# Scatter stage: the number row of the one-hot comparisons is read from PSUM instead of SBUF

## The edit

One row of numbers 0 to 127, the same in every partition, is copied as f32 into the last 128 columns of PSUM (the end of bank 7, behind the scan coefficients). Both one-hot comparisons read it there, not the bf16 copy in SBUF. ScalarE writes a block's scan coefficients only after that block's one-hots, since they lie in the same bank.

```diff
+                iota_ps = psum[:, 8 * 512 - P:8 * 512]
...
                 def one_hot(h, c0):
                     nc.vector.tensor_tensor(
-                        lo1[h][:, :, :], iota_b[:, :].unsqueeze(1).broadcast_to([P, RT, P]),
+                        lo1[h][:, :, :], iota_ps.unsqueeze(1).broadcast_to([P, RT, P]),
                         lo_s[:, bass.ds(c0, RT)].unsqueeze(2).broadcast_to([P, RT, P]), ALU.is_equal)
                     nc.vector.tensor_tensor(
-                        hi1[h][:, :, :], iota_b[:, 0:NBE].unsqueeze(1).broadcast_to([P, RT, NBE]),
+                        hi1[h][:, :, :], iota_ps[:, 0:NBE].unsqueeze(1).broadcast_to([P, RT, NBE]),
                         hi_s[:, bass.ds(c0, RT)].unsqueeze(2).broadcast_to([P, RT, NBE]), ALU.is_equal
                     ).then_inc(hot, 1)
...
                 def _(act):
-                    act.wait_ge(prep, 5)
+                    act.wait_ge(prep, 6)
...
                             act.wait_ge(hc_ok, n)
                             act.wait_ge(scanned, n)
+                            act.wait_ge(hot, n)
                             nc.scalar.copy(cfd[:, :, 1:RT + 1],
                                            same_d[:, bass.ds(c0, RT)].unsqueeze(1).broadcast_to([P, DW, RT]))
...
                     p.link(nc.vector.memset(cfd[:, :, 0], 0.0))
+                    p.link(nc.vector.tensor_copy(iota_ps, iota_f[:, :]))
```

## The computation

```
gate = silu(edge_attr @ F1W + F1b) @ F2W + F2b
gate = gate + (emb[atom_z[src]] * (emb[atom_z[dst]] @ adapt)).sum(-1, keepdims=True)
cw   = where(distances < CUT, 0.5 * (cos(pi * distances / CUT) + 1.0), 0.0)
mj   = node_mult[dst]
msg  = gate * h[dst] * (cw * mj)[:, None]
agg  = segment_sum(msg, src, num_segments=N)
...                      # layers: segment_max, segment_sum over src
```

## The kernel as it stood

| what | value |
|---|---|
| measured time, median of 3 | 14420.36 us |
| the profiled execution's own time | 14382.77 us |
| its span | 14380.9 us |
| first and last indirect DMA of the scatter stage start at | 697.7 and 2809.8 us |
| in 300 us of that stage (1400 to 1700): POOL busy | 232.06 us |
| DVE busy | 218.93 us |
| ACT busy | 191.58 us |
| PE busy | 256.80 us |

### Profiler output for the unedited kernel

How to read it: one execution, slowest core, us unless ns; L and a number is a source line. 1 busy time by engine, 2 the same in 40 slices (tenths; PEclk the granted TensorE clock), 3 DMA queues, 4 the chain that set the end, 5 groups by cost and what they waited for, 6 DMA issues and landing times. The chain is left out here.

```text
span 14380.9 us, 86025 instructions
## 1 busy us (share of the span) xinstructions
PE 2558.5 (18%) x17725; PEld 1847.0 (13%) x17725; DVE 6924.8 (48%) x9974; ACT 4726.9 (33%) x5307; POOL 10024.2 (70%) x10181
## 2 busy tenths in 40 slices
PE   7688888600000000100000100000100000000000
PEld 3366666400000000100000100000100000000000
DVE  8677777698444444444444444444444444211112
ACT  7666666576222222222222222222222222111111
POOL 2277777644777776777776777776777776677776
PEclk9977777655555555555555555555555555555555
DMA  8033333486333333333333333333333333111111
GB/s 322 17 111 112 111 111 112 138 323 239 87 94 94 95 97 74 87 96 94 94 95 77 86 96 94 94 94 76 87 94 96 94 94 79 35 42 41 40 40 37
DMA packets 1412762, 1438.93 MB, mean 100 GB/s; under 512 B 1074228, under 2 KB 1158900, under 8 KB 1397988
## 3 DMA queue, kind: packets, MB, share of 16 engines
q1 hardware_dynamic: 1017094, 694.29, 17.8%
q0 software_dynamic: 347104, 503.20, 14.9%
q10 hardware_dynamic: 48510, 240.90, 4.1%
HBM read 925.19 MB, written 512.45 MB: 100 GB/s over the span
## 5 line engine op out<-in xcount | busy, mean ns | idle before, releaser
L1479 POOL DMA_INDIRECT arena<-node_rows,ea x6272 | 5943.1, 948 | 2037.1 <-issue 2002.5
L1566 DVE SCALAR_TENSOR_TENSOR arena<-ea,arena 128x1120 f32<-128x1120 f32 x224 | 299.4, 1337 | 3904.1 <-DMA arena<-node_rows,ea 3904.1
L900 POOL DMA_INDIRECT edge_rows_by_src<-rows_pl,pos_pl x1568 | 1635.9, 1043 | 512.2 <-issue 472.4
L1479 POOL DMA_INDIRECT arena<-source_rows,pair_i x1568 | 1479.5, 944 | 545.9 <-issue 500.0
L1617 DVE TENSOR_TENSOR_SCAN v<-banks,v 128x1421 f32<-128x1421 f32 (+1 forms) x280 | 869.7, 3106 | 1450.3 <-ACT v L1501 1442.6
L1713 PE MATMUL banks<-ident,vc 128*49 128x128 f32 x6 | 2.5, 422 | 8186.1 <-DVE diag L1729 8186.1
L1511 ACT ACTIVATE banks<-d 128x28 f32<-128x28 f32 x224 | 44.5, 198 | 4228.4 <-DVE d L1597 4228.4
L1713 PEld LDWEIGHTS banks<-ident,vc 128*49 128x49 f32 x6 | 0.9, 157 | 8187.7 <-issue 8187.7
L1523 ACT COPY so<-v 128x1372 f32<-128x1372 f32 (+1 forms) x280 | 760.0, 2714 | 181.4 <-DVE v L1617 181.4
L1572 DVE TENSOR_TENSOR_SCAN banks<-banks,qi 128x1392 f32<-128x1392 f32 x224 | 686.7, 3066 | 7.7
L1501 ACT COPY v<-arena 128x1344 f32<-128x1344 f32 x56 | 137.6, 2457 | 1317.1 <-DMA arena<-source_rows,pair_i 1317.1
(11 more groups left out here) (351 smaller groups left out, 12120.3 us busy)
## 6 DMA issues: line engine op xcount, KB each, us to landing
state_rows<-so ACTq DMA_DIRECT2D x336, 700.0 KB, 3.3
arena<-fill_rows SPq DMA_DIRECT2D x280, 672.0 KB, 11.5
ea<-edge_rows_by_src SPq DMA_DIRECT2D x224, 574.0 KB, 5.4
arena<-node_rows,ea POOLq DMA_INDIRECT x6272
er<-edge_rows_by_src SPq DMA_DIRECT2D x37, 2408.0 KB, 9.9
dst_fill_rows<-zeros_cn SPq DMA_DIRECT2D x56, 1134.0 KB
new_d_pl<-dst_fill_rows SPq DMA_DIRECT2D x196, 324.0 KB
arena<-edge_rows_by_src SPq DMA_DIRECT2D x19, 2408.0 KB, 9.8
```

The source lines that it names most:

```text
L900: nc.gpsimd.indirect_dma_start(out=wide, out_offset=bass.IndirectOffsetOnAxis(ap=pos[q][:, j:j + 1], axis=0), in_=rows[q][:, j, :], in_off ...
L1479: nc.gpsimd.indirect_dma_start(out=out, out_offset=None, in_=src, in_offset=bass.IndirectOffsetOnAxis(ap=idx, axis=0)).then_inc(m["g_lande ...
L1566: nc.vector.scalar_tensor_tensor(gh[:, :, 0:RBF], ea[h][:, :, 0:RBF], 0.1, gh[:, :, 0:RBF], ALU.mult, ALU.add).then_inc(m["rows_used"][h], 1)
```

## Forecast, written ahead of the run

GpSimd's 1568 indirect DMAs were taken to set the scatter stage's pace. Of 114 us excess, 40 us was left to the multiplication, leaving 75 us gain, all on the path: 14345 us, range 14300 to 14394.

## On the chip

Change in run time: -0.71%.

The kernel after takes 14318.26 us, the median of 4 runs (14316.35 to 14319.69), against 14421.62 us for the kernel before; the ratio is 0.9929, with a 95% interval of 0.9917 to 0.9941. The change saves 103 us.

What follows compares the result with a forecast made beforehand.

Steps and rivals of the forecast that it cites:

- GpSimd sets the pace: Scatter stage: GpSimd's 1568 indirect DMAs, 1043 ns each, bound it; 472.4 of 512.2 us idle is issue, hardly any waiting.
- the forecast's 10.8: Scatter stage: eight indirect DMAs of 1.34 us each make a block of 10.8 us, and the stage is 196 such blocks.
- two inputs in SBUF are the cause: Scatter stage: VectorE's reads of two SBUF tensors block GpSimd's DMAs; with the row in PSUM, one-hots behave like the scan.
- the excess over the undisturbed DMA: Scatter stage: (1043 - 970) ns x 1568 = 114 us, read as GpSimd blocked by VectorE's two-input reads, mostly the one-hots.
- ScalarE's added wait: Puts ScalarE's coefficients behind the second one-hot, at most about 2.4 us later; hidden, as the following copy waits for its load.
- The multiplication that keeps both inputs in SBUF: Line 1052 blocks GpSimd as before or somewhat more often; an estimated 0.2 us per block, 40 us, stays.
- 75: Gain in us left after the multiplication's 40 us, all on the path, as GpSimd has no wait to turn it into.
- The other side: Added wait makes the compute loop set the pace; half a microsecond per block gives 14518 us; chance of slower 0.03.

## Review

### Why the prediction was right, and which term was mis-sized

The main cause: VectorE operations that read two tensors in SBUF held up GpSimd's indirect DMAs, and GpSimd's DMAs set the pace of the scatter stage. With the one-hots' number row in PSUM the 1568 DMAs take 977 ns each, not 1043, and the stage ends 104.4 us sooner; the whole program took 103 us less (14421.62 to 14318.26 us). The forecast was 14345 us, between 14300 and 14394, for this reason.

- That GpSimd sets the pace was right. The idle time between its DMAs stayed at 512 us, and the fall of its busy time, 104.4 us, equals the fall of the stage. (Eight DMAs of 1.34 us make 10.7 us, not the forecast's 10.8; the sum doesn't use it, and the measured stage has 2112.1 / 196 = 10.8 us a block.)
- That two inputs in SBUF are the cause was argued from a few neighbours in the timeline and is now shown. With the same f32 row read from SBUF, and all else as in the change, the kernel took 14382.63 us, a ratio to before of 1.0 (0.999 to 1.001), and the mean DMA took 1044 ns. So neither the new type nor ScalarE's later coefficients bring the gain. In the trace before, 513 DMAs started at least 0.04 us into an operation with one input in SBUF (two scans, a reduction, two other products) that ran on for at least 0.25 us, with no two-input operation running likewise, and none of them took over 0.98 us. The mean DMA took 1044 ns with both inputs of these operations in SBUF, 977 with the one-hots down to one, 970 with the multiplication's large operation down to one as well.
- That nearly all the excess over the undisturbed DMA, 114 us, is such waiting was right. With the multiplication's small factor in PSUM too, the DMAs' busy time is 1521.6 us, 114.3 less than before. The forecast showed a DMA held up by the short one-hot and one held up by the multiplication; the long one-hot (1.21 us), which it did not show, cost nearly as much in the trace before as the short one (0.56 us), 46 us on 59 DMAs against 51 us on 136.
- That ScalarE's added wait costs nothing was right, for a reason that the forecast did not name. It allowed the coefficients to come up to 2.4 us later and expected that to be hidden behind a copy that waits for its load. That copy does still wait, but the coefficients were hardly later at all: after the first block, whose wait ends before GpSimd starts, the added wait shows 18 times in the whole stage, for 10 us together. In one block of the trace after, the short one-hot ends at 1580.88 us, and ScalarE, busy with the previous block's rows, comes to the coefficients at 1582.34.
- The sum missed in one term. The multiplication that keeps both inputs in SBUF was expected to block as before or somewhat more often and was given 0.2 us per block, 40 us in all, an estimate that no row gave. In the trace before, the DMAs that it held up lost 17 us. After the change it costs less still: with its small factor moved to PSUM as well, the DMAs' busy time fell by another 9.9 us, and none took longer than 987 ns; so the term was 10 us. That is 30 us more gain than forecast, and it covers the distance from 75 to 103. After the change the multiplication starts 0.5 to 0.8 us after a DMA's start in 160 of 166 blocks (timeline, 900 to 2600 us), before in 88 of 158. It lasts 0.84, while the next DMA starts 1.27 us after the last; so it overlaps the next start by little or nothing. Why it keeps that place was not tried; that SyncE loads a block's input when GpSimd's older rows have landed, and so ties VectorE's work to GpSimd's steps, is a reading of the code.

The other side, a compute loop made longer than GpSimd's, didn't come about: GpSimd waited for VectorE's last product 9 times in 2000 us, 34.9 of its 37.3 us at the start.

### What to carry to other kernels

Where GpSimd's indirect DMAs set the pace, compare their mean with their median, 1043 against 971 ns here: the difference times their number, 113 us, is an estimate of what something else holds up (114 us were gained here when all of it was gone), and the timeline names it by what runs when a long one starts. If those are VectorE operations with two inputs in SBUF, a constant operand moved to PSUM cost VectorE nothing here (1212 ns for 1215) and gave GpSimd back 104 us.

Which one to move first could not be read off the trace before: there the two one-hots cost about the same, 46 and 51 us, yet moving the row for the 0.56 us one alone brought 88 us, and for the 1.21 us one 51 to 57 us. Moving the short one's operand also moved where the long one falls against GpSimd's starts (its loss fell from 46 to 7.5 us), so count again after each step, or move all.

### What the runs showed of the hardware

In the trace before, an indirect DMA was held up only by a VectorE operation that was running as it started or that began within 0.10 us of its start. All 242 DMAs that started at least 0.04 us into a one-hot or the multiplication, with 0.25 us or more of it left, took longer than 1.0 us. In 64 cases a long one-hot started 0.02 us or more after a DMA's start, behind the multiplication, and the DMA took at most 0.99 us, though the one-hot ran beside it for the rest of it. How long a held-up DMA takes goes by the operation's end: all 195 that a one-hot held up in that trace ended 0.83 to 0.86 us after the one-hot did, the 72 beside the multiplication 0.78 to 0.81 us after its end. One that started at 1518.89 beside a one-hot that ended at 1518.84 + 0.56 = 1519.40 took 0.39 us longer than the usual 0.97. If it went on as soon as the one-hot ended, it stood still from about 1519.01, an estimated 0.12 us after its start. The 0.16 us operation that makes the multiplication's factor fits that: where it started 0.06 to 0.10 us after a DMA's start, in 12 cases, the DMA lost 0.03 to 0.06 us. The profile does not show what the DMA waits for at that point.

The two savings don't add up. Moving the row for the long one-hot alone saved 51 us of GpSimd's time, for the short one 88, for both 104. With the short one moved, its own 51 us went, and the long one's loss fell with it, from 46 to 7.5 us: it now started 0.0 to 0.4 us after a DMA's start in 153 of 165 blocks, before in 91 of 158, and so met fewer DMAs. With the long one moved instead, the short one kept 47 of its 51 us. Why the operations fall so was not tried; that a held-up DMA shifts all later ones against VectorE's work is a likely reason.

The same kernel before took 14421.62 us in the one set of runs and 14385.56 in the other. In the trace after, taken in the first set, the gathers of the later passes took 955 ns, in the traces of the second 947 to 949. Why was not tried.
